# A two-round graph network kernel: counting degrees in the first aggregation, and one-hots of the edge sum made in f16 and widened on ScalarE

## The chip, the cores and the metric

The kernel runs on one NeuronCore of one Trainium2 chip. The metric is device time in microseconds (us) of one execution. The engines are PE (TensorE: matmuls, with weight loads shown apart as PEld), DVE (VectorE), ACT (ScalarE), POOL (GpSimd), and SP (SyncE, which here only issues DMAs).

## The reference, cut to what matters

There are 12,500 nodes with 64 features and 400,000 directed edges, sorted by destination, each with 64 edge features. Three aggregations over the edges are needed, one by each of these sums:

```
agg  = segment_sum(x[src], dst)              # round 0
deg  = segment_sum(ones_like(dst), dst)      # how many edges end in a node
mean = agg / maximum(deg, 1)
h    = relu(concat([x, mean]) @ W_fc + b_fc) + x @ W_res + b_res
x    = layernorm(x + h)

# twice (rounds 1 and 2), with relu between:
msg  = x[src] @ Wm + bm + edge_attr @ We + be
out  = segment_sum(msg, dst) + x @ Ws + bs

x    = layernorm(x + out)
```

The kernel uses that a sum commutes with a matrix: `segment_sum(edge_attr @ We)` is `segment_sum(edge_attr) @ We`, so the edge features are summed once, and the bias of a message counts `deg` times.

## The kernel before, in words

Nodes lie in 98 blocks of 128 (a node is a partition, its block is a column group). `acc` holds the accumulators, `early` and `union` are two large pieces of SBUF that hold different things at different stages. Semaphores order everything by hand; each engine has one instruction stream, written out per stage.

**Preparation** (0 to 612 us). DVE, POOL and PE work out from the sorted destinations which groups of 128 edges touch which block. PE transposes tables, ACT copies them out.

**First projection** (612 to 744 us, lines 549, 557, 767, 816, 1047 to 1053, 1165, 1168). `y = x @ W_fc[64:128]` for all nodes, split into three bf16 parts whose sum is y in full precision (`yparts`, 192 columns a node). It goes in 14 steps of 7 blocks. In each step SP loads 7 blocks of x, PE turns them (`turn`: one transpose a block, line 767), ACT copies the turned blocks to SBUF (line 1047), PE multiplies them with `w_y0` (7 f32 matmuls, line 816: the turned block, 64 x 128, is the stationary operand, `w_y0` with 64 columns the moving one), ACT writes the high part (line 1050), DVE the rest (line 549), ACT the middle part (line 1053), DVE the low part (line 557), and SP stores the three parts of the step to the table `y_tab` in DRAM (line 1168). SP goes through this in a fixed order: load step i+2, wait for the low part of step i, store step i, load step i+3. PE's order is turn(i), multiply(i-1). DVE's is rest(i), low(i-1).

**Round 0** (744 to 2423 us). For each of 84 destination blocks (42 loop turns of two, j = 0 and 1) a dense matrix A (nodes by 128) is built. DVE compares codes with lane numbers to one-hots of 392 and 128 columns in a ring of 16 slots (`pairs`, line 584). PE multiplies two one-hots for each of 32·K steps into one of four PSUM banks (line 855; K is 5, 3, 2 and then 1 for the last 54 blocks). ACT copies the banks into `abuf` (line 1077), and SP stores the matrix for the later rounds. Between those steps PE works off the matrix of the block before in 8 pieces (`dense`, line 836: 98 matmuls, 192 bf16 columns each), and at the end of a block it works off one group of G = 8 gathered tiles (`g_multiply`, line 829, 24 matmuls of 64 columns). Such a tile is 128 rows of `y_tab`, fetched by POOL (8 indirect DMAs, line 967). `g_stage` on ACT (line 1058) gives POOL the indices. DVE adds the results into `acc` at fixed steps of the next block (lines 614 to 628).

**Edge sum** (2423 to 3277 us, lines 670 to 703, 896, 985, 1191). The edge features are summed by destination in 728 groups of 640 edges, 8 slots in turn (`EB` = 8), 5 matmuls a group (`EG` = 5). For each group:

- SP loads 160 KB of edge features into `feats[:, h, 0, :]` (line 1191).
- POOL makes `rel_e`, the destination less the block's first node, 5 numbers a partition (line 985).
- DVE compares it with 128 lane numbers and writes 5 one-hots of 128 columns in f32 (`hot_e`, line 686).
- PE multiplies five times in f32: the one-hot is the stationary operand (128 x 128). The moving one has 128 columns, 64 of features and 64 of a constant part whose first column is 1 and the rest 0, which gives the degree (line 896).
- DVE adds 65 columns of the result to `eas` (line 693), four groups behind.

After that come the second projection with its layer norm (3280 to 3333 us) and rounds 1 and 2 (to 5300 us), which read the stored matrices back and use the same `dense` and `g_multiply`.

## Time and profile before

| | |
|---|---|
| median of 3 runs | 5319.62 us (5313.12 to 5336.09) |
| profiled execution | 5323.41 us |
| its span, first to last instruction | 5321.6 us |
| mean granted TensorE clock | 0.949 of 2.4 GHz |
| busy: PE, PEld, DVE, ACT, POOL | 4122, 3615, 3410, 1259, 2807 us |

In the profile a group of instructions is named by its line in the kernel, its engine, its operation and the tiles written and read, then its shapes (partitions x elements, type), its count, its busy time, the mean duration of one, and the idle time of the engine just before. For PE two partition numbers stand as contracted rows*output columns. An f32 matmul stands in the trace as two weight loads and two matmuls, so the 3640 matmuls of the edge sum are 7280 records. "PEclk" is the granted clock: 1.00 is 2.4 GHz, 0.50 is 1.2 GHz. "DMA share" is the mean busy share of 16 DMA engines.

### The profile page before, as it was taken

What the parts mean: (1) busy time and instruction counts of PE and PEld (TensorE: products, weight loads), DVE (VectorE), ACT (ScalarE), POOL (GpSimd) and SP (SyncE); (2) the same over time, 40 slices, a digit from 0 to 9 for tenths busy, and PEclk for the clock granted to TensorE, in tenths of its full rate; (3) what the DMA queues carried; (4) which work ended last, traced back from release to release, by engine and by line L of the source; (5) the groups of instructions that cost most, each with busy time, mean ns of one, the idle gap of its engine ahead of it and who ended that gap; (6) DMA issues with size and microseconds to landing.
All of it is one profiled execution on the core that took longest, in us unless ns stands there. A gap on an engine that the chain in (4) does not pass through costs nothing.

```text
span 5321.6 us, 129689 instructions
## 1 busy us (share of the span) xinstructions
PE 4122.3 (77%) x43406; PEld 3614.9 (68%) x43406; DVE 3410.2 (64%) x6714; ACT 1258.5 (24%) x1938; POOL 2806.7 (53%) x2985
## 2 busy tenths in 40 slices
PE   0000357888899999997999999788898868888885
PEld 0000234566667777776999998788888868888885
DVE  5995449999998888885888887433333333333334
ACT  0000223455567777771000001200000020000000
POOL 0036003243347666663444443677777777777774
PEclk9999569999999999998999999899999989999997
DMA  3014112244346665654555554788998869989985
GB/s 123 0 27 46 25 42 109 110 163 155 143 178 228 228 233 225 235 221 138 147 147 147 147 146 111 270 326 321 346 336 329 326 221 342 343 329 341 349 334 187
DMA packets 350737, 1087.02 MB, mean 204 GB/s; under 512 B 157069, under 2 KB 250260, under 8 KB 284965
## 3 DMA queue, kind: packets, MB, share of 16 engines
q1 hardware_dynamic: 281520, 977.51, 50.1%
q0 software_dynamic: 69152, 108.73, 8.2%
q8 instruction: 31, 0.51, 0.0%
q14 instruction: 34, 0.28, 0.0%
HBM read 793.76 MB, written 295.45 MB: 205 GB/s over the span
## 4 chain that ended last, share of the span: by engine, by line
PE 45%; DVE 15%; POOL 15%; issue 14%; DMA 7%; DVEq 1%; ACT 1%; SPq 0%; POOLq 0%; another core or an unknown queue 0%; ACTq 0%
PE ps L836 17%; PE ps L896 15%; POOL msg L967 14%; PE ps L855 8%; DVE union L584 5%; DMA msg<-y_tab,idx 4%; PE ps L829 2%; DVE early L426 2%; DVE early L445 2%; DVE early L433 2%; DMA abuf<-in_dst_dram 1%; POOL abuf L921 1%; DMA abuf<-x_pad 1%; PE ps L816 1%; PE ps L767 1%
## 5 line engine op out<-in xcount | busy, mean ns | idle before, releaser
L967 POOL DMA_INDIRECT msg<-y_tab,idx x2016 | 2199.3, 1091 | 1492.5 <-issue 631.4
L836 PE MATMUL ps<-union,abuf 128*128 128x192 bf16 x16464 | 1447.0, 252 | 27.9 <-DMA abuf<-a_dram 27.9
L836 PEld LDWEIGHTS ps<-union,abuf 128*128 128x128 f16 x16464 | 1404.5, 100 | 36.8 <-DMA abuf<-a_dram 28.3
L584 DVE TENSOR_TENSOR union<-lane,union 128x1568 f16<-128x1568 f16 x1984 | 1280.9, 695 | 28.4 <-PE ps L855 22.0
L1077 ACT ACTIVATE abuf<-ps 128x784 f16<-128x784 f32 x1344 | 1060.2, 822 | 595.9 <-PE ps L855 584.0
L855 PE MATMUL ps<-union 128*128 128x392 f16 x3968 | 844.6, 332 | 140.2 <-DVE union L584 126.5
L896 PE MATMUL ps<-union,abuf 128*128 128x128 f32 x7280 | 815.1, 275 | 16.8 <-DVE early L693 16.8
L896 PEld LDWEIGHTS ps<-union,abuf 128*128 128x128 f32 x7280 | 814.9, 192 | 17.2 <-DVE early L693 17.2
L836 PE MATMUL ps<-early,abuf 128*128 128x192 bf16 x8330 | 797.4, 246 | 0.0
L836 PEld LDWEIGHTS ps<-early,abuf 128*128 128x128 f16 x8330 | 708.0, 98 | 91.7 <-issue 0.3
L577 DVE TENSOR_TENSOR acc<-acc,ps 128x64 f32 x1352 | 298.7, 221 | 661.2 <-DVE acc L577 315.3
L686 DVE TENSOR_TENSOR abuf<-rel_e,lanef 128x640 f32<-128x640 f32 x728 | 598.1, 822 | 102.4 <-issue 99.4
L855 PEld LDWEIGHTS ps<-union 128*128 128x128 f16 x3968 | 307.5, 98 | 492.3 <-issue 161.2
L985 POOL TENSOR_TENSOR rel_e<-abuf,base_e 128x5 f32 x728 | 367.8, 506 | 490.1 <-DVE abuf L686 426.2
L1058 ACT ACTIVATE idx<-src_g 128x8 int32 (+1 forms) x252 | 52.2, 208 | 1753.3 <-PE ps L829 1672.1
L829 PE MATMUL ps<-msg,hot_g 128*128 128x64 bf16 x6048 | 232.8, 198 | 235.5 <-DMA msg<-y_tab,idx 128.3
L829 PEld LDWEIGHTS ps<-msg,hot_g 128*128 128x128 f16 x6048 | 211.0, 101 | 269.1 <-DMA msg<-y_tab,idx 147.3
L753 PE MATMUL ps<-ident,small 128*64 128x128 f32 x1 | 0.4, 394 | 474.2 <-DVE small L473 474.2
L566 DVE TENSOR_TENSOR hot_g<-code_g,lane 128x1024 f16<-128x1024 f16 x252 | 308.7, 1225 | 87.0 <-DVE acc L577 81.1
L651 DVE TENSOR_REDUCE part_d<-ps 128x64 f32<-128x192 f32 x168 | 60.1, 358 | 458.3 <-PE ps L836 458.3
L753 PEld LDWEIGHTS ps<-ident,small 128*64 128x64 f32 x1 | 0.1, 129 | 474.2 <-issue 474.2
L1024 ACT ACTIVATE abuf<-ps 64x896 f32<-64x896 f32 x14 | 12.6, 897 | 837.1 <-PE ps L767 837.1
(178 smaller groups left out, 1833.9 us busy)
## 6 DMA issues: line engine op xcount, KB each, us to landing
abuf<-a_dram SPq DMA_DIRECT2D x336, 1568.0 KB
a_dram<-abuf SPq DMA_DIRECT2D x84, 3136.0 KB
union<-in_edge_attr_dram SPq DMA_DIRECT2D x728, 160.0 KB, 2.2
msg<-y_tab,idx POOLq DMA_INDIRECT x2016
y_tab<-union SPq DMA_DIRECT2D x28, 336.0 KB, 2.7
abuf<-x_pad SPq DMA_DIRECT2D x28, 224.0 KB, 3.0
y_tab<-early SPq DMA_DIRECT2D x14, 336.0 KB, 2.7
x_tab<-abuf SPq DMA_DIRECT2D x14, 224.0 KB, 3.1
```

The source lines that it names most:

```text
L426: step(V.tensor_scalar(hits, last16, sc[:, 0, g:g + 1], 0.0, ALU.is_lt, ALU.add, accum_out=small[:, 5, g:g + 1]))
L566: V.tensor_tensor(hot_g[:, j * G:(j + 1) * G, :], code_g[:, bass.ds((it * 2 + j) * G, G)].unsqueeze(2).to_broadcast([P, G, P]), lane16[:, ...
L577: V.tensor_tensor(to, to, ps[:, 6 + j, k * D:(k + 1) * D], ALU.add).then_inc(s_add[r], 1)
L584: return V.tensor_tensor(to.rearrange("p s (c u) -> p s c u", u=2), lanes.unsqueeze(1).to_broadcast([P, HB, width // 2, 2]), codes[:, whic ...
L686: V.tensor_tensor(hot_e[:, h, :, :], rel_e[:, h, :].unsqueeze(2).to_broadcast([P, EG, P]), lanef[:, :].unsqueeze(1).to_broadcast([P, EG, P ...
L829: last = nc.tensor.matmul(ps[:, 6 + j, k * D:(k + 1) * D], hot_g[:, s, :], msg[:, s, c * D:(c + 1) * D], start=c == 0, stop=c == 2)
L836: last = nc.tensor.matmul(ps[:, bank, 0:3 * D], abuf[:, buffer, hi * P:(hi + 1) * P], ycols[r][:, hi, :], start=hi == 0, stop=hi == HIS - 1)
L855: nc.tensor.matmul(ps[:, w % 4, 0:WIN], hot_c[:, n, WIN:WIN + P], hot_c[:, n, 0:WIN], start=c == 0, stop=c == K - 1)\
L896: last = nc.tensor.matmul(ps[:, h, 0:2 * D], hot_e[:, h, j, :], feats[:, h, :, j * D:(j + 1) * D], start=j == 0, stop=j == EG - 1)
L967: pool.indirect_dma_start(msg[:, s, :], None, y_tab, bass.IndirectOffsetOnAxis(ap=idx[:, s:s + 1], axis=0)).then_inc(gathered[r][j], 16)
L985: nc.gpsimd.tensor_tensor(rel_e[:, h, :], flat(dst_e[:, bass.ds(grp[h], 1), :]), base_e[:, bass.ds(i * EB + h, 1)].to_broadcast([P, EG]), ...
L1077: A.activation(abuf[:, j, :].rearrange("p (h w d) -> p w h d", w=WPB, d=WD) [:, w:w + 2, :, :], ps[:, w % 4:w % 4 + 2, 0:WIN].rearrange("p ...
```

## The change

Four things change together.

1. **Degree in round 0.** Each node's row of y gets a 65th column in each of the three parts, 1.0 in the high part and 0 in the other two. Round 0's aggregation then counts the edges of each node in column 64 of `acc`, which is 65 wide now. The table of round 0 has rows of 195 bf16 numbers (390 bytes), rounds 1 and 2 have a table of their own with 192. `dense` in round 0 moves 195 columns, `g_multiply` 65. The eighth tile of a group no longer fits its PSUM bank and goes to column 256 of the bank that `dense` uses, so PE and DVE wait for one another at other places: PE begins `dense` after `gred` rather than `b_red`, and DVE waits for `gsum` before its reduction. DVE's additions sit 2·K steps later in a block.
2. **Edge sum of 64 columns.** The constant part of `feats` goes, and with it two memsets. The moving operand of the edge matmul has 64 columns.
3. **One-hots by pairs.** POOL writes each number of `rel_e` twice, in f16. DVE compares two groups at once (128 x 1280) and writes f16 to `mark_e`, laid out as in `pairs`. ACT copies that to the f32 tile `hot_e`. DVE waits for ACT (`e_hot`), ACT for DVE (`e_mark`) and PE (`e_mm`), PE for ACT.
4. **First projection by block pairs.** 7 steps of 14 blocks. Two blocks of x lie side by side and are turned together (128 x 128), and `w_y0` becomes a 128 x 128 matrix with the weights twice on its diagonal. A step still has 7 transposes and 7 matmuls. SP stores a step one step later than before.

What SP has in its stream for the first projection, before and after. `abuf<-x_pad` is a load of x, `y_tab<-early` or `y_tab65<-early` a store of a step's three parts, and b_turn, b_low, x_turn and x_low count PE's turns and DVE's low parts.

```order
L1165 DMA abuf<-x_pad 128x7x64 [waits s_xpad,s_v]
L1165 DMA abuf<-x_pad 128x7x64
L1165 DMA abuf<-x_pad 128x7x64 [waits b_turn]
L1168 DMA y_tab<-early 128x7x192 [waits b_low]
L1165 DMA abuf<-x_pad 128x7x64 [waits b_turn]
```

```order
L1240 DMA abuf<-x_pad 128x14x64 [waits s_xpad,s_v]
L1240 DMA abuf<-x_pad 128x14x64
L1240 DMA abuf<-x_pad 128x14x64 [waits x_turn] x2
L1244 DMA y_tab65<-early 128x14x195 [waits x_low]
L1240 DMA abuf<-x_pad 128x14x64 [waits x_turn]
```

Four loads stand before the first store now, three before, and each moves twice as many blocks.

What PE has in the edge loop for the first two groups, before and after. e_in counts SP's loads, e_hot the one-hots, e_add DVE's additions.

```order
L893 REGISTER_ALU [waits e_in0]
L894 ISA [waits e_hot0]
L896 MATMUL ps<-union,abuf 128x128 [waits e_add]
L896 MATMUL ps<-union,abuf 128x128 x4
L894 REGISTER_ALU [waits e_hot1,e_in1]
```

```order
L947 REGISTER_ALU [waits e_in0]
L948 ISA [waits e_hot0]
L950 MATMUL ps<-union,abuf 128x64 [waits e_add]
L950 MATMUL ps<-union,abuf 128x64 x4
L948 REGISTER_ALU [waits e_hot0,e_in1]
```

The count of matmuls is the same, the output is 64 columns wide, and two groups share one e_hot.

What DVE has in the same loop, before and then after, and last what ACT has there (nothing before). e_rel counts POOL's results.

```order
L686 TENSOR_TENSOR abuf<-rel_e,lanef 128x640 [waits e_rel0,e_mm0]
L691 ISA [waits e_mm4]
L693 REGISTER_ALU [waits e_add]
L693 ISA
L693 TENSOR_TENSOR early<-early,ps 128x65
L686 TENSOR_TENSOR abuf<-rel_e,lanef 128x640 [waits e_rel1,e_mm1]
```

```order
L730 TENSOR_TENSOR union<-rel_e,lane16 128x1280 [waits e_rel1,e_rel0,e_hot0]
L738 ISA [waits e_mm4]
L740 REGISTER_ALU [waits e_add]
L740 ISA
L740 TENSOR_TENSOR early<-early,ps 128x64
L738 REGISTER_ALU [waits e_mm5]
```

```order
L1162 UNCONDITIONAL_BRANCH
L1162 ISA
L1165 REGISTER_ALU
L1167 ACTIVATE abuf<-union 128x1280 x4
L1162 REGISTER_ALU
```

DVE's comparison for two groups has moved ahead of both additions, and ACT copies between DVE and PE.

The diff, cut to what these four parts do:

```diff
-        acc_all = sb("acc", [P, 1 + BLOCKS, D])
+        acc_all = sb("acc", [P, 1 + BLOCKS, F1])
...
-        w_y0 = sb("w_y0", [D, D])
+        w_y0 = sb("w_y0", [P, 2, D])
...
-        feats = union[:, 0:2 * EB * EG * D].rearrange("p (s o c) -> p s o c", s=EB, o=2)
+        feats = union[:, 0:EB * EG * D].rearrange("p (s c) -> p s c", s=EB)
+        mark_e = union[:, EB * EG * D:EB * EG * (D + P // 2)].bitcast(F16).rearrange("p (s j c) -> p s j c", s=EB, c=P)
...
+        def tile_ps(r, j, k):
+            if r == 0 and k == G - 1:
+                return ps[:, 5 - j, LONE:LONE + F1]
+            return ps[:, 6 + j, k * width_of[r]:(k + 1) * width_of[r]]
...
+            step(V.memset(yparts[0][:, :, :, D:F1], 0.0))
+            step(V.memset(yparts[0][:, :, 0, D:F1], 1.0))
...
-                                    part, odd = divmod(q - 8 * K, 2 * K)
+                                    part, odd = divmod(q - 10 * K, 2 * K)
...
                                         dve.wait_ge(b_used[j], it + (1 + j))
+                                        dve.wait_ge(gsum[0][1 - j], it + (1 + j))
...
-                step(V.memset(feats[:, :, 1, :], 0.0))
-                step(V.memset(feats[:, :, 1, :].rearrange("p s (j d) -> p s j d", d=D)[:, :, :, 0:1], 1.0))
...
                     for h in range(EB):
-                        dve.wait_ge(e_mm[h], i + 1)
-                        dve.wait_ge(e_rel[h], i + 1)
-                        V.tensor_tensor(hot_e[:, h, :, :], rel_e[:, h, :].unsqueeze(2).to_broadcast([P, EG, P]),
-                                        lanef[:, :].unsqueeze(1).to_broadcast([P, EG, P]), ALU.is_equal)\
-                            .then_inc(e_hot[h], 1)
+                        if h % 2 == 0:
+                            two = slice(h, h + 2)
+                            dve.wait_ge(e_hot[h // 2], i + 1)
+                            dve.wait_ge(e_rel[h], i + 1)
+                            dve.wait_ge(e_rel[h + 1], i + 1)
+                            V.tensor_tensor(mark_e[:, two, :, :].rearrange("p s j (c u) -> p (s j) c u", u=2),
+                                            rel_e[:, two, :, :].rearrange("p s j u -> p (s j) u").unsqueeze(2)
+                                            .to_broadcast([P, 2 * EG, P // 2, 2]),
+                                            lane16[:, 0:P].rearrange("p (c u) -> p c u", u=2).unsqueeze(1)
+                                            .to_broadcast([P, 2 * EG, P // 2, 2]),
+                                            ALU.is_equal).then_inc(e_mark[h // 2], 1)
...
-                        V.tensor_tensor(to, to, ps[:, b, 0:F1], ALU.add).then_inc(e_add, 1)
+                        V.tensor_tensor(to, to, ps[:, b, 0:D], ALU.add).then_inc(e_add, 1)
...
+                            for b in range(NB):
+                                last = nc.tensor.matmul(both(h, b), turned_b[h][:, b * P:(b + 1) * P],
+                                                        w_y0[:, :, :].rearrange("f c d -> f (c d)"), start=True, stop=True)
...
-                        last = nc.tensor.matmul(ps[:, bank, 0:3 * D], abuf[:, buffer, hi * P:(hi + 1) * P],
+                        last = nc.tensor.matmul(ps[:, bank, 0:3 * width_of[r]], abuf[:, buffer, hi * P:(hi + 1) * P],
...
-                                        pe.wait_ge(b_red[1 - j], it + (1 + j))
+                                        pe.wait_ge(gred[0][j], it + (1 + j))
...
                             for j in range(EG):
-                                last = nc.tensor.matmul(ps[:, h, 0:2 * D], hot_e[:, h, j, :],
-                                                        feats[:, h, :, j * D:(j + 1) * D],
+                                last = nc.tensor.matmul(ps[:, h, 0:D], hot_e[:, h, j, :],
+                                                        feats[:, h, j * D:(j + 1) * D],
                                                         start=j == 0, stop=j == EG - 1)
...
+                    act.wait_ge(s_v, mark["zeros_e"])
+                    with act.Fori(0, ESTEPS // EB) as i:
+                        for h in range(0, EB, 2):
+                            act.wait_ge(e_mark[h // 2], i + 2)
+                            act.wait_ge(e_mm[h], i + 1)
+                            act.wait_ge(e_mm[h + 1], i + 1)
+                            A.activation(hot_e[:, h:h + 2, :, :], mark_e[:, h:h + 2, :, :], ACT.Copy)\
+                                .then_inc(e_hot[h // 2], 1)
...
+                if r == 0:
+                    for i in range(-2, XITER):
+                        if i + 2 < XITER:
+                            h = i % 2
+                            if i >= 0:
+                                sp.wait_ge(x_turn, i + 1)
+                            sp.dma_start(x_pairs[h].rearrange("p b (u d) -> p (b u) d", u=2),
+                                         rows[:, x_blocks(i + 2), :]).then_inc(x_in[h], 16)
+                        if i >= 1:
+                            sp.wait_ge(x_low, i)
+                            sp.dma_start(y_rows[:, x_blocks(i - 1), :], ycols[0][:, x_blocks(i - 1), :]).then_inc(y_st, 16)
```

## Rows read from the trace of the kernel before

**Rows 1.** Windows: stretch, its length; PE, PEld, DVE, ACT, POOL busy; PEclk, DMA share, GB/s.

```profile
612.00:744.00 132.00, 64.46 (x294) 55.02 (x294) 16.64 (x30) 27.13 (x43) 0.00 (x0) 0.53 0.23 56
1310.00:2425.00 1115.00, 1054.99 (x10400) 768.45 (x10397) 966.72 (x1925) 810.91 (x1098) 672.93 (x514) 1.00 0.56 210
2462.00:3277.00 815.00, 815.00 (x7280) 814.91 (x7280) 671.61 (x1458) 0.00 (x0) 366.15 (x722) 1.00 0.51 145
```

**Rows 2.** The page, costliest groups: edge sum, and dense matmuls of round 0.

```profile
L896 PE MATMUL ps<-union,abuf 128*128 128x128 f32 x7280 | 815.1, 275 | 16.8 <-DVE early L693 16.8
L896 PEld LDWEIGHTS ps<-union,abuf 128*128 128x128 f32 x7280 | 814.9, 192 | 17.2 <-DVE early L693 17.2
L836 PE MATMUL ps<-early,abuf 128*128 128x192 bf16 x8330 | 797.4, 246 | 0.0
```

**Rows 3.** The timeline of weight loads: start, us, then the group.

```profile
621.59 1.63 PEld L816 LDWEIGHTS ps<-w_y,abuf 64*128 64x128 f32 x14 [0.20 <-issue]
630.45 3.06 PEld L816 LDWEIGHTS ps<-w_y,abuf 64*128 64x128 f32 x14 [0.38 <-issue]
734.94 6.05 PEld L816 LDWEIGHTS ps<-w_y,abuf 64*128 64x128 f32 x28 [0.38 <-issue]
3290.89 1.64 PEld L786 LDWEIGHTS ps<-w_in,abuf 65*128 65x128 f32 x14 [1.33 <-ACT abuf L1024]
```

**Rows 4.** The windows view of short stretches; the granted clock stands third from the end.

```profile
621.50:623.50 2.00, 1.86 (x16) 1.63 (x14) 0.58 (x1) 1.01 (x2) 0.00 (x0) 1.00 0.00 0
735.47:738.88 3.41, 3.41 (x18) 3.41 (x17) 0.07 (x1) 1.14 (x3) 0.00 (x0) 0.50 0.00 0
738.88:742.29 3.41, 2.30 (x11) 2.11 (x10) 1.58 (x3) 1.37 (x3) 0.00 (x0) 0.50 0.36 101
2448.95:2462.00 13.05, 0.00 (x0) 0.00 (x1) 8.44 (x7) 0.00 (x0) 1.64 (x7) 0.50 0.34 101
2462.57:2465.98 3.41, 3.41 (x18) 3.41 (x17) 3.41 (x9) 0.00 (x0) 2.36 (x6) 0.50 0.06 8
2465.98:2469.40 3.42, 3.42 (x33) 3.42 (x32) 2.43 (x6) 0.00 (x0) 0.93 (x4) 0.99 0.42 128
```

**Rows 5.** The lines view by shape: what ACT, DVE and POOL operations cost.

```profile
L584 DVE TENSOR_TENSOR union<-lane,union 128x1568 f16<-128x1568 f16 x992 | 963.0, 971 | 28.4 <-PE ps L855 22.0
L686 DVE TENSOR_TENSOR abuf<-rel_e,lanef 128x640 f32<-128x640 f32 x728 | 598.1, 822 | 102.4 <-issue 99.4 <-POOL rel_e L985 3.0
L693 DVE TENSOR_TENSOR early<-early,ps 128x65 f32 x728 | 159.8, 219 | 40.8 <-issue 35.4 <-PE ps L896 0.5
L1047 ACT ACTIVATE abuf<-ps 128x896 f32<-128x896 f32 x28 | 25.7, 917 | 6.7 <-PE ps L767 6.6
```

**Rows 6.** The timeline of one step of the first projection.

```profile
702.02 1.70 PE L767 MATMUL ps<-ident,abuf 128*64 128x128 f32 x7 [5.43 <-DMA abuf<-x_pad]
703.65 3.25 PE L816 MATMUL ps<-w_y,abuf 64*128 64x64 f32 x14
...
706.94 0.54 ACT L1050 ACTIVATE early<-ps 128x448 bf16<-128x448 f32 x1 [2.27 <-PE ps L816]
...
707.51 0.62 DVE L549 TENSOR_TENSOR abuf<-ps,early 128x448 f32<-128x448 f32 x1 [9.16 <-ACT early L1050]
708.05 0.61 DVE L557 TENSOR_TENSOR early<-abuf,early 128x448 bf16<-128x448 f32 x1
708.70 0.36 SPq L1168 DMA_DIRECT2D y_tab<-early  x1
709.10 0.56 SPq L1165 DMA_DIRECT2D abuf<-x_pad  x1
...
712.57 1.70 PE L767 MATMUL ps<-ident,abuf 128*64 128x128 f32 x7 [5.67 <-DMA abuf<-x_pad]
```

**Rows 7.** The waits view, 1310 to 2425 us: who waited for whom, us, times, longest.

```profile
PEld ps L855 <- ACT abuf L1077: 95.1, 280, 1.9
PE ps L855 <- DVE union L584: 34.8, 115, 1.5
```

More of the change, by code:

```diff
@@ L326, in gnn_program @@
         HALVES = NITER // 2
+        XITER = HALVES
+        x_blocks = lambda i: slice(i * 2 * NB, (i + 1) * 2 * NB)
         assert NITER % 2 == 0
@@ L1046, in _ @@
                             act.wait_ge(b_prod, k)
-                        A.activation(turned_b[h][0:rows, :], turned_ps(h, rows), ACT.Copy).then_inc(b_turned, 1)
+                        A.activation(turned_b[h], turned_ps(h, P), ACT.Copy).then_inc(b_turned, 1)
                     if 0 <= i < NITER:
```

243 lines of the change are left out of this document (148 added, 95 removed).

## Prediction

> **What bounds the kernel now.** I read the windows by stage first, to see which engine fills which stage. In the edge sum [rows 1] PE is busy 815.0 of 815.0 us, while DVE has 671.6, POOL 366.2, ACT nothing, and the DMA engines are at 0.51. So only PE's own pace counts there. In the first projection no engine fills its stage: PE has 64.5 of 132 us, ACT 27.1, DVE 16.6, which is the mark of a chain of latencies. In round 0 from 1310 us on PE has 1055 of 1115 us and DVE 967.
>
> Then the page's groups for the edge sum [rows 2]: 7280 records of weight loads in 814.9 us, so one record begins every 0.112 us, and matmuls (815.1 us) run beside the loads at the same pace. The question that decides the case is which of the two sets this 0.112 us, because the change halves the columns that a matmul moves and leaves the stationary operand at 128 x 128 in f32. The weight-load timeline answers it [rows 3]: at full clock (1.00, first of [rows 4]) 14 loads with 64 moving columns take 1.63 us, and 14 loads with 128 moving columns take 1.64 us. Half the columns buy 0.01 us in 1.64. The pace is that of the loads.
>
> Last the clock. Before the edge sum PE stands still for 13.05 us and the granted clock is 0.50, that is 1.2 GHz [rows 4].
>
> **Part 1, the edge sum: what 64 columns do at full clock.** 7280 records x 0.112 us = 815 us, as before, less at most 7280 x 0.01/14 = 5 us. Take 3 us of gain.
>
> The Trainium skill, "TensorE: Matmul & The Clock Gate", section "LDWEIGHTS (loading the stationary operand)", says the same of the cause: a load takes P/1.2 ns with P its columns, so 107 ns for 128, whatever moves afterwards. By that figure alone 7280 records would take an estimated 777 us, some 35 us less than by the rows. I go by the rows.
>
> **Part 2, the clock in the edge sum.** Two stretches of [rows 4] stand side by side. From 2462.57 to 2465.98 PE is busy throughout (3.41 of 3.41 us) with 128 moving columns at clock 0.50, and the next stretch has 0.99. From 735.47 to 738.88 PE is just as busy (3.41 of 3.41), loads and all, with 64 moving columns at clock 0.50, and the next stretch has 0.50 again, though PE worked on for 2.30 us of it. Both begin a record at the same distance. What differs is how long columns move: 128 columns fit between two records, so 64 fill about half of that (estimate from these rows). The edge loop after the change does what PE did at 735 us, for 728 groups on end, and it starts at 1.2 GHz as before: of the idle stretch only some 2 us go (part 5). So I expect the clock to stay at 0.50 through the whole edge sum. One thing is not the same: line 816 contracts 64 partitions, the edge sum 128.
>
> The price: from 735.47 to 738.88 17 records are touched in 3.41 us, so one begins every 3.41/16 = 0.213 us. The 28 loads of [rows 3] give 6.05/28 = 0.216 with the tail of the last, the 14 give 3.06/14 = 0.219. I take 0.213: 7280 x 0.213 = 1551 us, which is 736 us more than 815. Upper end 7280 x 0.219 = 1594 us; lower end, if the clock rises after all, 810 us.
>
> The Trainium skill, same page, section "What's actually happening", says that the gate follows how busy PE has been and that activity releases the throttle. Taken at its word, an engine that loads weights without pause is busy and would be at 2.4 GHz. The row at 735 us speaks against that reading, the one at 2462 us for it.
>
> **Part 3, the other engines in the edge sum.** Per pair of groups PE now takes 20 x 0.213 = 4.3 us (2.2 at full clock). ACT copies 128 x 1280: 0.917 us are 896 columns [rows 5], so 1280 x 0.917/896 = 1.3 us. DVE compares 1280 in f16 in pairs: 0.971 x 1280/1568 = 0.8 us, where two of 0.822 stood, and adds twice 0.2 us. POOL has 366/728 = 0.5 us a group; even if DVE's f16 form held it up by all its 0.8 us, it would need 1.8 us a pair. Load, comparison, copy and matmul lie in a chain, but four groups of lead cover it: the chain from an addition over the comparison and the copy to the matmul is some 0.3 + 0.8 + 1.3 + 0.3 us = 2.7 us against 4.3. So 0 us. Without this cover (PE at an ideal half) ACT would set the pace with 1.4 us a pair.
>
> **Part 4, the first projection.** Before: 14 steps in 132 us; in the timeline [rows 6] one step lasts 712.57 - 702.02 = 10.55 us. It is a loop: load (709.10 to 712.57, 3.5), turn 1.6, multiply 3.3, high part 0.5, rest 0.6, low part 0.6, store and load issue 0.4. SP issues a load only behind the store that waits for the low part. After: 7 steps, and since a store stands one step later, two loads fall into one turn of the loop. The terms of that turn: SP 0.4, load of 448 KB 5.0, turn 1.7, multiply 3.3 (still 14 records, now 128 columns, same pace by [rows 3]), high part 0.9, rest and low part 1.1 each (twice the columns of 0.62), some 0.7 between: 14.2 us for two steps. Walked through, the low parts come about 20, 25, 34, 39, 48, 50 and 53 us after the first load. I take 56 us, so 132 - 56 = 76 us gained. The bounds: the load as short as now (3.5) and part of the matmuls at full clock, 44 us; the load twice as long, 69 us: 63 to 88 us gained. What is late next is the store's landing, before POOL's first gather, which round 0 hides, since the first blocks wait for DVE.
>
> **Part 5, round 0 and small things.** `dense` moves 195 columns instead of 192: 797.4 us x 3/192 = 12 us over all, of which the blocks where DVE sets the pace hide a part. PE's waits for ACT (95.1 us) and DVE (34.8) in the later blocks [rows 7] are cover too. DVE's additions and reductions grow by 1 in 64, under 2 us in all. The moved waits (`gred` for `b_red`, `gsum` earlier) find their event past, because DVE makes the one-hots that PE needs next only after it has passed them; they sit in front of DVE's next comparisons, so if one were late, PE's ring of 16 would run dry. A gathered row is 390 bytes instead of 384; nothing in the trace has such rows, so its bounds are -1 and +35 us, and I take 0 to 2. Together round 0: +10 us (+2 to +45). Two short memsets before the first projection: +1 us. Before the edge loop DVE saves some 3 us of memsets and the chain gets ACT's first copy of 1.3 us: -2 us. Strides of 65 in the later rounds: 0.
>
> **The sum**, against the profiled execution of 5323.4 us: 5323.4 + 736 (clock) - 76 + 10 + 1 - 2 = 5992 us, leaving out the 3 us of part 1, which belong to the full clock. That execution lies 4 us above the median of the runs, so the forecast is 5988 us.
>
> **The rivals.**
>
> - *The clock rises in the edge sum.* If loads count as work, or if 128 partitions do what 64 did not at 735 us, PE is at 2.4 GHz within a few us as at 2465.98, and the stage is 812 us. Then 5319.6 - 3 - 76 + 10 + 1 - 2 = 5250 us, faster by 1.3%. This is the case on the other side; it decides at the first few us of the edge loop, for a clock that has risen finds the same work from then on. For it: PE has no pause there at all. Against it: [rows 4] at 735.47. By the skill's figure for a load it would be some 35 us less, an estimate of 5215 us.
> - *The loads don't bind.* If 64 columns did shorten a record, ACT's 1.4 us a pair would set the pace: 364 x 1.4 = 510 us, so 305 us less, 4945 us. Against it: 1.63 beside 1.64 us [rows 3].
> - *The rows of 390 bytes cost much.* If every other block's moving operand, which now starts 2 bytes off a multiple of 4, cost half as much again, 797.4 x 0.25 = 200 us come on top of the forecast: 6190 us. No row shows such an operand, either way.
>
> **How the numbers follow.** Clock stays low 0.80, clock rises 0.14, loads don't bind 0.03, odd rows 0.03. The first's own range is 5950 (projection 88 gained, round 0 +2, and some rise of the clock) to 6060 us (0.219 a record and round 0 +45); it holds nearly all of its 0.80, so the range is 5950 to 6060 us. What a measurement can tell from no change here is 0.5%, 27 us. Faster by more 0.17, within 0.01, slower by more 0.82.
>
> **What would show it.** In the changed profile the matmul of the edge sum has 64 columns, 7280 records, and some 1550 us of weight loads; the windows over that stage have PEclk 0.50 from end to end; DVE and ACT wait for PE. The first projection takes 50 to 60 us, with its steps two by two. `dense` of round 0 is 1.5% longer. I am wrong if PEclk is 1.00 after the first few us of the edge loop; in that case the stage is as long as before and the total near 5250. If records come closer than 0.11 us at full clock, then the load isn't the bound.

## The result and the profile after

The changed kernel takes 6001.92 us (median of 8 runs, 5988.97 to 6016.79), the kernel before 5320.49 us beside it (8 runs, 5313.12 to 5336.09). The ratio is 1.128, with a 95% interval of 1.126 to 1.129: slower by 12.8%. The profiled execution took 6018.46 us; its span is 6016.6 us.

Where the 695.0 us between the two spans lie, stage by stage:

| stage | before | after | difference | forecast |
|---|---|---|---|---|
| preparation | 612.4 | 623.1 | +10.7 | +1 (memsets) |
| first projection | 131.6 | 58.2 | -73.4 | -76 |
| round 0 | 1679.5 | 1689.2 | +9.7 | +10 |
| prelude of the edge sum | 38.6 | 36.8 | -1.7 | -2 |
| edge sum | 815.1 | 1553.3 | +738.2 | +736 |
| second projection, rounds 1 and 2 | 2044.5 | 2055.9 | +11.4 | 0 |

The forecast of a stage is what the prediction's terms give for it. About 2 us of the preparation's 10.7 are the change's: by DVE's timeline 9.6 us pass from the start of the memset of `acc` to that of the next long one, 7.5 before, with the two short memsets between. The rest is no effect that can be told, since the length of this stage varies between profiled executions: 612.4 and 617.7 us in two with the preparation of the kernel before, 613.7 to 623.1 us in seven with the changed one.

First the windows over the stages and over short stretches after the change (length; PE, PEld, DVE, ACT, POOL busy; granted clock, DMA share, GB/s).

```profile
623.00:681.00 58.00, 25.87 (x147) 24.63 (x147) 14.81 (x15) 18.47 (x21) 0.00 (x0) 0.68 0.93 112
1247.00:2372.00 1125.00, 1068.48 (x10390) 805.55 (x10388) 959.43 (x1922) 810.04 (x1097) 648.42 (x513) 1.00 0.56 209
2407.00:3960.00 1553.00, 1552.67 (x7278) 1552.68 (x7279) 436.33 (x1092) 461.68 (x364) 131.92 (x720) 0.50 0.28 76
2407.00:2410.50 3.50, 3.17 (x15) 3.18 (x16) 1.46 (x5) 2.72 (x3) 1.62 (x6) 0.50 0.01 2
2410.50:2420.00 9.50, 9.50 (x47) 9.50 (x46) 2.45 (x6) 2.54 (x2) 0.73 (x4) 0.50 0.29 79
2600.00:2800.00 200.00, 200.00 (x940) 200.00 (x939) 56.51 (x141) 59.77 (x47) 17.15 (x94) 0.50 0.28 77
3960.00:4040.00 80.00, 68.09 (x320) 63.83 (x320) 46.55 (x79) 24.37 (x35) 17.42 (x18) 0.50 0.21 47
```

The third row answers to the last of [rows 1]. PE is as full there as it was, with no gap in 1553 us, and yet the clock is 0.50 (1.2 GHz) from end to end. The fourth and fifth answer to the last two of [rows 4]: with 128 moving columns the clock stood at 0.99 in the second stretch, with 64 it still has 0.50. In the sixth, 939 records in 200 us are 213 ns each. DVE, ACT and POOL have less to do in a longer stage: 436, 462 and 132 us of 1553.

The page's slices of the granted clock, after and then before, show the same at one glance: eleven slices at 0.5, where the kernel before has a single one, in its preparation.

```profile
PEclk9998799999999998555555555559999998999997
```

```profile
PEclk9999569999999999998999999899999989999997
```

The page's costliest groups after the change, which answer to [rows 2] and [rows 5]:

```profile
L950 PE MATMUL ps<-union,abuf 128*128 128x64 f32 x7280 | 1553.3, 421 | 15.6 <-DVE early L740 15.6
L950 PEld LDWEIGHTS ps<-union,abuf 128*128 128x128 f32 x7280 | 1553.1, 333 | 15.8 <-DVE early L740 15.8
L889 PE MATMUL ps<-early,abuf 128*128 128x195 bf16 x8330 | 828.7, 248 | 0.0
L1167 ACT ACTIVATE abuf<-union 128x1280 f32<-128x1280 f16 x364 | 462.8, 1271 | 1093.6 <-DVE union L730 1093.6
L1039 POOL TENSOR_TENSOR rel_e<-abuf,base_e 128x10 f16 x728 | 133.8, 205 | 1445.9 <-DVE union L730 1392.9
L740 DVE TENSOR_TENSOR early<-early,ps 128x64 f32 x728 | 161.1, 221 | 1018.0 <-PE ps L950 1007.5
L730 DVE TENSOR_TENSOR union<-rel_e,lane 128x1280 f16<-128x1280 f16 x364 | 299.4, 823 | 95.1 <-issue 92.3
```

The two PE groups have the count they had, and nearly twice the busy time. All that PE waited for in the edge stage are the 15.6 us ahead of its first matmul. The other engines' idle times run in a circle that ends at PE: ACT waits for DVE's comparisons (1093.6 us), DVE for PE (1007.5 us).

### The profile page after: what moved, and what is told of

Read it like the earlier page. It is cut to its first block, busy times and chain, and to the rows that moved or that the text cites. A ratio compares the mean times of both kernels' runs of the same rounds, so it can differ in the third digit from the quotient of the medians.

```text
span 6016.6 us, 129686 instructions
## 1 busy us (share of the span) xinstructions
PE 4868.9 (81%) x43259; PEld 4392.1 (73%) x43259; DVE 3171.3 (53%) x6337; ACT 1712.1 (28%) x2281; POOL 2542.3 (42%) x2985
## 4 chain that ended last, share of the span: by engine, by line
PE 50%; POOL 16%; DVE 13%; issue 12%; DMA 6%; DVEq 2%; ACT 1%; another core or an unknown queue 0%; POOLq 0%; SPq 0%; ACTq 0%
PE ps L950 26%; POOL msg L1021 15%; PE ps L889 12%; PE ps L908 9%; DVE union L628 4%; DMA msg<-y_tab,idx 3%; DVE early L455 2%; DVE early L474 2%; DVE early L462 1%; PE ps L881 1%; POOL abuf L975 1%; DMA abuf<-in_dst_dram 1%; PE ps L833 1%; PE ps L814 1%; DMA abuf<-x_pad 1%
## 5 line engine op out<-in xcount | busy, mean ns | idle before, releaser
L1021 POOL DMA_INDIRECT msg<-y_tab,idx x2016 | 2169.2, 1076 | 1454.2 <-ACT idx L1130 639.0
L950 PE MATMUL ps<-union,abuf 128*128 128x64 f32 x7280 | 1553.3, 421 | 15.6 <-DVE early L740 15.6
L950 PEld LDWEIGHTS ps<-union,abuf 128*128 128x128 f32 x7280 | 1553.1, 333 | 15.8 <-DVE early L740 15.8
L889 PE MATMUL ps<-early,abuf 128*128 128x195 bf16 x8330 | 828.7, 248 | 0.0
L1167 ACT ACTIVATE abuf<-union 128x1280 f32<-128x1280 f16 x364 | 462.8, 1271 | 1093.6 <-DVE union L730 1093.6
L1039 POOL TENSOR_TENSOR rel_e<-abuf,base_e 128x10 f16 x728 | 133.8, 205 | 1445.9 <-DVE union L730 1392.9
L740 DVE TENSOR_TENSOR early<-early,ps 128x64 f32 x728 | 161.1, 221 | 1018.0 <-PE ps L950 1007.5
L621 DVE TENSOR_TENSOR acc<-acc,ps 128x64 f32 (+1 forms) x1352 | 300.6, 222 | 659.0 <-DVE acc L621 317.1
L881 PE MATMUL ps<-msg,hot_g 128*128 128x64 bf16 (+1 forms) x6048 | 246.1, 198 | 224.9 <-DMA msg<-y_tab,idx 183.0
L730 DVE TENSOR_TENSOR union<-rel_e,lane 128x1280 f16<-128x1280 f16 x364 | 299.4, 823 | 95.1 <-issue 92.3
## 6 DMA issues: line engine op xcount, KB each, us to landing
y_tab<-early SPq DMA_DIRECT2D x7, 682.5 KB, 10.2
```

Source lines behind the costliest of these rows:

```text
L621: V.tensor_tensor(to, to, tile_ps(r, j, k).unsqueeze(1), ALU.add).then_inc(s_add[r], 1)
L730: V.tensor_tensor(mark_e[:, two, :, :].rearrange("p s j (c u) -> p (s j) c u", u=2), rel_e[:, two, :, :].rearrange("p s j u -> p (s j) u") ...
L740: V.tensor_tensor(to, to, ps[:, b, 0:D], ALU.add).then_inc(e_add, 1)
L881: last = nc.tensor.matmul(tile_ps(r, j, k), hot_g[:, s, :], msg[:, s, c * width_of[r]:(c + 1) * width_of[r]], start=c == 0, stop=c == 2)
L889: last = nc.tensor.matmul(ps[:, bank, 0:3 * width_of[r]], abuf[:, buffer, hi * P:(hi + 1) * P], ycols[r][:, hi, :], start=hi == 0, stop=hi ...
L950: last = nc.tensor.matmul(ps[:, h, 0:D], hot_e[:, h, j, :], feats[:, h, j * D:(j + 1) * D], start=j == 0, stop=j == EG - 1)
```

## The experiments

**1. Make the moving operand wide again, and nothing else.** Four of the five matmuls of a group move 128 columns: their own 64 and the next 64 in memory, whose results land in PSUM columns that nobody reads. Load count, one-hots and waits stay; the order of the five changes.

```diff
-for j in range(EG):
-    last = nc.tensor.matmul(ps[:, h, 0:D], hot_e[:, h, j, :], feats[:, h, j * D:(j + 1) * D],
-                            start=j == 0, stop=j == EG - 1)
+for n, j in enumerate((0, EG - 1, *range(1, EG - 1))):
+    wide = D if j == EG - 1 else 2 * D
+    last = nc.tensor.matmul(ps[:, h, 0:wide], hot_e[:, h, j, :], feats[:, h, j * D:j * D + wide],
+                            start=n == 0, stop=n == EG - 1)
```

> The changed kernel, but four of the five matmuls of an edge group move 128 columns: their own 64 and the 64 of the next matmul's features, whose sums nobody reads. The fifth moves 64. DVE, ACT, POOL and the loads are those of the changed kernel. Theory (too few moved columns keep the clock at 1.2 GHz): PEclk is near 1.00 through the edge sum, its PE time falls from 1553 to about 815 us, and the total is 5250 to 5275 us. Rival (something else in the new edge loop slows PE, such as ACT standing in the chain or writing beside PE's reads): the edge sum stays near 1553 us and the total near 6000 us.

Measured: 5260.02 us (4 runs, 5247.03 to 5262.62), ratio to the kernel before 0.988, interval 0.984 to 0.991. The windows of the edge stage and of the second projection behind it:

```profile
2399.00:3214.00 815.00, 814.98 (x7276) 814.99 (x7277) 428.06 (x1090) 459.85 (x363) 131.24 (x720) 1.00 0.49 145
3214.00:3272.00 58.00, 39.46 (x300) 35.40 (x299) 43.87 (x77) 21.39 (x31) 17.40 (x18) 0.88 0.25 56
```

Twice the columns in four of five matmuls, and the stage is 738 us shorter. So with the new loop, the width of the moving operand decides; the one-hots by pairs on ScalarE and the new waits cost nothing that shows, even at full clock, where a pair of groups takes 2.2 us rather than 4.3.

**2. The same from the other side.** The kernel before, with 64 moving columns in its edge matmuls; it leaves out the degree. Its f32 one-hots, its 8 slots and its projection stay.

```diff
-last = nc.tensor.matmul(ps[:, h, 0:2 * D], hot_e[:, h, j, :], feats[:, h, :, j * D:(j + 1) * D],
+last = nc.tensor.matmul(ps[:, h, 0:D], hot_e[:, h, j, :], feats[:, h, 0, j * D:(j + 1) * D],
```

> The kernel before, where the edge matmul moves only the 64 feature columns and DVE adds 64; the degree is left out (taken as 1), so the mean of round 0 is not the reference's. One-hots stay in f32 on DVE. Theory: the halved columns alone make the slowdown, edge sum near 1553 us, PEclk 0.50, total 6045 to 6080 us. Rival (the f16 one-hots, the pairs or ACT are needed for it): edge sum near 815 us, total near 5320 us.

Measured: 6063.09 us (one run). Its page:

```profile
L896 PE MATMUL ps<-union,abuf 128*128 128x64 f32 x7280 | 1553.3, 421 | 16.9 <-DVE early L693 16.9
L896 PEld LDWEIGHTS ps<-union,abuf 128*128 128x128 f32 x7280 | 1553.1, 333 | 17.2 <-DVE early L693 17.2
```

The same 1553.3 us to a tenth as in the changed kernel, with everything else as in the kernel before but DVE's additions, which are 64 wide. Width alone is enough to lose the clock. The same page shows what POOL's unchanged operation costs when DVE is busy for less of the stage:

```profile
L985 POOL TENSOR_TENSOR rel_e<-abuf,base_e 128x5 f32 x728 | 200.3, 276 | 1382.4 <-DVE abuf L686 1327.7
```

In the kernel before it took 506 ns.

**3. Give the edge sum a high clock to begin with.** 70 f16 matmuls of 384 columns (nobody reads their results) fill PE's pause ahead of the edge loop. The edge matmuls keep 64 columns.

```diff
+for _ in range(70):
+    nc.tensor.matmul(ps[:, 0, P:4 * P], lane16[:, 0:P], lane16[:, 0:3 * P], start=True, stop=True)
```

> The changed kernel, with 70 matmuls of 384 f16 columns into an unused part of PSUM between PE's last transposes and the edge loop, where PE stands idle for some 13 us. The edge loop is untouched (64 columns). Theory with a memory (a clock that has risen is kept by less work than it takes to raise it): PEclk stays 1.00 through the edge sum, which takes 812 to 818 us, total 5250 to 5280 us; it would also show that 64 columns are no faster than 128 at full clock. Rival (64 columns are too few at either level): the clock falls back within some us of the loop's start and the total stays near 6000 us. Rival (loads don't bind at full clock): edge sum well under 800 us.

Measured: the four executions took 5252.43, 6016.02, 5247.46 and 5991.90 us, with mean clocks 0.96, 0.83, 0.96 and 0.84; a median of such a set says nothing. The profiled one is the first. Its burst, the first stretch of the edge loop and 200 us inside it, and then the groups of its page:

```profile
2381.70:2394.80 13.10, 13.09 (x70) 7.36 (x70) 7.64 (x7) 1.36 (x2) 1.92 (x8) 0.87 0.34 100
2395.00:2398.50 3.50, 3.50 (x33) 3.50 (x33) 2.01 (x5) 2.23 (x2) 1.62 (x6) 1.00 0.19 51
2600.00:2800.00 200.00, 200.00 (x1793) 200.00 (x1793) 105.27 (x270) 113.88 (x90) 32.66 (x180) 1.00 0.50 146
```

```profile
L952 PEld LDWEIGHTS ps<-union,abuf 128*128 128x128 f32 x7280 | 813.0, 192 | 0.3 <-DVE early L740 0.3
L952 PE MATMUL ps<-union,abuf 128*128 128x64 f32 x7280 | 813.1, 275 | 0.0
```

This is the missing piece of the picture. Work that never raised the clock in 1553 us keeps it at 1.00 for 813 us once it is there. It also measures 64 columns at full clock over the whole stage: 813.1 us against 815.1 of [rows 2]. Half the columns are worth 2 us, so the columns don't set the pace. The weight loads are busy for 813.0 of the 813.1 us, which fits a pace set by them; no run has the same f32 matmuls without their loads.

**4. A longer burst**, 110 of the same matmuls, to see whether the two lengths came from the hand-over or from the loop.

```diff
-for _ in range(70):
+for _ in range(110):
```

> As the run with 70 f16 matmuls of 384 columns ahead of the edge loop, with 110 of them. Theory: whether the edge sum runs at full clock is decided by the clock that the burst hands over; a 64-column edge sum keeps full clock once it has it. The burst of 70 handed it over in some executions and not in others. If the longer burst hands it over always, every execution lasts 5250 to 5270 us (the 40 more matmuls cost 6.4 us at full clock, 384 columns / 2.4 GHz = 160 ns each), granted clock 0.96. Rival: 64 columns sit at the edge of what keeps the clock, and it falls at some later moment by chance, whatever the burst: then some executions are still at 5990 to 6020.

Measured: 5272.07, 5286.08, 5269.80 and 5286.40 us, clocks 0.95 to 0.96; ratio 0.991 (0.988 to 0.993). The kernel before took 5333.51 us on that chip, 13 us more than beside experiment 1, so the ratio is the number to compare. All four kept the high clock, as the theory of the hand-over says; had the clock fallen by chance somewhere in the loop, one would expect lengths between 5300 and 5980 us, and none of the eight executions of experiments 3 and 4 has one. Why two executions of experiment 3 were long isn't seen in a trace: the profiled one was short.

The lengths reach 16 us beyond the 5270 us that the theory allowed. Its profiled execution is 20 us longer than that of experiment 3: 7 us of them lie in the prelude, where the 40 more matmuls stand (43.2 us against 36.2), and 11.4 us behind the edge sum (2054.0 us against 2042.6). Its edge sum and its second projection:

```profile
2403.00:3216.00 813.00, 813.00 (x7282) 812.94 (x7280) 426.96 (x1088) 457.52 (x361) 129.55 (x714) 1.00 0.51 145
3220.00:3290.00 70.00, 63.27 (x294) 59.19 (x294) 41.58 (x71) 21.61 (x32) 15.56 (x16) 0.50 0.18 42
```

After an edge sum at 1.00, PE pauses for 4.7 us, the clock falls to 0.50, and it stays there through the second projection, as in the changed kernel.

**5. Take the f32 weight loads away.** The f16 one-hots go to PE as DVE writes them, and the features are split into an f16 high part (ACT) and an f16 rest (made by POOL, in two of eight groups by DVE). A group is ten f16 matmuls of 64 columns.

```diff
-for j in range(EG):
-    last = nc.tensor.matmul(ps[:, h, 0:D], hot_e[:, h, j, :], feats[:, h, j * D:(j + 1) * D], ...
+for n in range(2 * EG):
+    j, u = divmod(n, 2)
+    last = nc.tensor.matmul(ps[:, h, 0:D], mark_e[:, h, j, :], halves[:, h, u, j * D:(j + 1) * D], ...
...
-A.activation(hot_e[:, h:h + 2, :, :], mark_e[:, h:h + 2, :, :], ACT.Copy).then_inc(e_hot[h // 2], 1)
+A.activation(halves[:, h, 0, :], feats[:, h, :], ACT.Copy).then_inc(e_hi, 1)
...
+nc.gpsimd.tensor_tensor(halves[:, h, 1, :], feats[:, h, :], halves[:, h, 0, :], ALU.subtract)
```

> The edge sum in f16: the one-hots go to TensorE as they are written (no widening on ScalarE), and the features are split into an f16 high part (ScalarE) and an f16 rest (GpSimd, or VectorE for a part), so a group has ten f16 matmuls of 64 columns in place of five f32 matmuls with two weight loads each. Theory: the f32 weight loads are what sets the pace of the edge sum (2 per matmul, about 213 ns each at 0.50 clock), so without them the edge stage falls from 1553 us to 600 to 680 us, bound by VectorE's and GpSimd's work of 0.8 to 0.9 us a group of 728, even if the granted clock stays 0.50; total 5060 to 5140 us. Rival: a matmul of 64 columns costs the same at any type at this clock (213 ns for each of 14560): then the edge stage stays near 1553 us and the total near 6000.

Measured: 5217.24 us (4 runs, 5211.80 to 5224.48), ratio 0.979 (0.977 to 0.981). The edge stage lasts 762 us from its first addition to its last, against 1555 us in the changed kernel. 200 us of it, and some rows of its timeline (start, us, then the group):

```profile
2600.00:2800.00 200.00, 119.39 (x1920) 104.67 (x1920) 148.22 (x336) 89.24 (x191) 200.00 (x334) 0.50 0.55 157
```

```profile
2396.83 0.20 POOL L1048 TENSOR_TENSOR rel_e<-abuf,base_e 128x10 f16 x1 [50.73 <-issue]
...
2398.04 1.25 DVE L733 TENSOR_TENSOR union<-rel_e,lane 128x1280 f16<-128x1280 f16 x1 [3.53 <-POOL rel_e L1048]
2398.57 0.94 POOL L1048 TENSOR_TENSOR rel_e<-abuf,base_e 128x10 f16 x2
...
2399.42 1.24 PE L959 MATMUL ps<-abuf,union 128*128 128x64 f16 x20 [14.62 <-DVE early L747]
```

Twenty f16 matmuls in 1.24 us are 62 ns each, at a clock of 0.50, where one f32 record takes 213 ns: the rival is out. Even at the low clock PE is busy for only 119 of 200 us, so it isn't what bounds the stage now. Both operands change their type here, so the weight loads' share in the gain isn't separated from the matmuls' own. The stage fell less than I had expected (762 us, not 600 to 680; 5217 us in all, not 5060 to 5140), because POOL is now full (200.00 of 200): its subtraction of 10 numbers takes 0.20 us alone and 0.94 us for two while DVE's two-input f16 comparison runs, and DVE's comparison beside it takes 1.25 us (0.82 in the changed kernel).

**6. Align the rows of the first round's table.** A row of 195 numbers takes 448 bytes, in SBUF and in DRAM, instead of 390. Stores and gathers move all 448, and one more memset (2.4 us, in the preparation) clears the padding.

```diff
-YW, YW0 = BLOCKS * 3 * D // 2, BLOCKS * 3 * F1 // 2
+PITCH = 224
+YW, YW0 = BLOCKS * 3 * D // 2, BLOCKS * PITCH // 2
...
-y_tab = [nc.dram_tensor(f"y_tab{w}", [NPAD, 3 * w], BF16).ap() for w in (F1, D)]
+y_tab = [nc.dram_tensor(f"y_tab{n}", [NPAD, n], BF16).ap() for n in (PITCH, 3 * D)]
```

> The table rows of the first round padded from 195 to 224 values (390 to 448 bytes) in SBUF and in DRAM; 195 columns are still computed. Theory: rows of 390 bytes are what makes the seven table stores slow (10.2 us each for 682.5 KB, against 2.7 us for 336 KB before); with 448-byte rows a store lands in 5 to 6 us, the first projection falls from 58 to about 50 us, and the dense matmuls go from 86.4 to 85.2 ns, total 5985 to 6000 us. Rival: the store's time goes by its bytes or rows however they are cut: it stays at 10 us or more, and the projection at 58 us or above; total within 5 us of the changed kernel's 6002.

Measured: 6000.86 us (4 runs, 5994.19 to 6013.66), ratio 1.126 (1.123 to 1.128). The stores of the first projection (KB each, median us to landing) from the pages of the kernel before, the changed kernel and this one, and this one's first projection as a window:

```profile
y_tab<-early SPq DMA_DIRECT2D x14, 336.0 KB, 2.7
```

```profile
y_tab<-early SPq DMA_DIRECT2D x7, 682.5 KB, 10.2
```

```profile
y_tab<-early SPq DMA_DIRECT2D x7, 784.0 KB, 5.3
622.50:671.00 48.50, 23.56 (x147) 22.40 (x147) 14.85 (x16) 18.67 (x22) 0.00 (x0) 0.75 0.67 148
```

15% more bytes land in half the time, the DMA share falls from 0.93 to 0.67, and the projection from 58.2 to 48.4 us, as the theory had it. The changed kernel's profiled execution is at the long end here: over the seven profiled executions with 390-byte rows in DRAM the stores take 8.6 to 11.3 us and the projection 53.2 to 58.2, over the three with 448-byte rows 5.3 us and 48.4 to 48.5, so the gain is 5 to 10 us. The first round keeps its 1689.4 us, although its dense matmuls got faster (84.2 ns apart rather than 86.4, read from the last 98; 813.3 us busy rather than 828.7). PE waits 8.1 us for gathered rows from 1310 to 2360 us instead of 2.6, which is a part of it. So the gain is real in its stage and hardly to be told in the total (ratios 1.128 and 1.126, whose intervals overlap).

**7 and 8. What makes round 0 longer.** Two variants, one run each. In the first, only the SBUF rows are 196 numbers apart, so that each moving operand starts on a multiple of 4 bytes; in the second, the dense matmuls also move 192 of the 195 columns (the sum of the last three is left out).

```diff
-YW, YW0 = BLOCKS * 3 * D // 2, BLOCKS * 3 * F1 // 2
+YW, YW0 = BLOCKS * 3 * D // 2, BLOCKS * (3 * F1 + 1) // 2
```

```diff
-last = nc.tensor.matmul(ps[:, bank, 0:3 * width_of[r]], abuf[...], ycols[r][:, hi, :], ...
+last = nc.tensor.matmul(ps[:, bank, 0:3 * D], abuf[...], ycols[r][:, hi, 0:3 * D], ...
```

> The changed kernel with the rows of round 0's table 196 numbers (392 bytes) apart in SBUF instead of 195, so that every block's moving operand in dense starts at a multiple of 4 bytes; 195 columns move as before and the table in DRAM is unchanged. In the changed kernel 98 such matmuls on end take 8.63 us, in the kernel before (192 columns) 8.09; three more columns account for 0.12. Theory (a start 2 bytes off a multiple of 4 costs the other 0.42): 8.2 us for the 98, total 5985 to 6000 us. Rival (the odd count of columns or the odd row length costs): still 8.6 us, total as the changed kernel.

> The changed kernel with SBUF rows of the first round's table 196 values apart, and its dense matmuls moving 192 of the 195 columns, so the last three columns (the degree among them, in part) are left out of the dense sum. Read is the length of round 0: 1679.5 us in the kernel before, 1689.2 in the changed one, 1685.5 with rows 196 apart and 195 columns. Theory: the wider dense matmuls make the whole growth; with 192 columns (82.5 ns apart) round 0 lasts 1679 to 1682 us. Rival: part of the growth comes from the moved additions and waits or from the 65-column multiplies of the gathered tiles; then it stays at 1684 us or above. The total is 5995 to 6010 us either way.

Measured: 6007.09 and 5992.64 us in all. Round 0 takes 1679.5 us in the kernel before, 1689.2 in the changed one, 1685.5 with rows 196 apart and 1681.3 with 192 columns as well. The pages' rows of the two:

```profile
L889 PE MATMUL ps<-early,abuf 128*128 128x195 bf16 x8330 | 818.3, 247 | 0.0
```

```profile
L889 PE MATMUL ps<-early,abuf 128*128 128x192 bf16 x8330 | 797.3, 246 | 0.0
```

Of the 31.3 us that `dense` gained in busy time (828.7 against 797.4 in [rows 2]), rows 390 bytes apart rather than 392 make 10.4, and 195 columns rather than 192 make 21.0. The theory of the first variant holds in small part: a row distance of 392 was to bring the last 98 matmuls down by 0.42 us, and it brings 0.12 (85.2 ns apart, down from 86.4); its total, 6007.09 us, lies above the 5985 to 6000 that were expected, that of the second just under its 5995. And with 448 bytes (experiment 6) the same 195 columns are 84.2 ns apart, so part of what is put to the three columns also goes by where the rows lie.

For the length of round 0 the variants give 3.7 and 4.2 of the 9.7 us, and leave 1.8. These are differences of single executions: with the same code in this stage, the kernel before and experiment 2 have 1679.5 and 1677.3 us, the changed kernel and four versions with its round 0 have 1686.9 to 1689.2. So the moved waits and the wider additions cost nothing that can be told. Nor is the split firm: experiment 6 took 15.4 us of busy time from `dense`, and its round 0 got no shorter.

The stores tell something too. Both variants still write rows of 390 bytes, 390 bytes apart in DRAM, but from SBUF rows that start at multiples of 4 bytes, and their stores take 9.0 us to land, within the 8.6 to 11.3 of the others. So it isn't the start off a multiple of 4 in SBUF that makes these stores slow.

**9. The two mends together**, 128 columns (experiment 1) and rows of 448 bytes (experiment 6).

> The two mends together: four of five edge matmuls move 128 columns (the upper 64 are thrown away), and the first round's table rows are padded to 448 bytes. Theory: the effects add, since they lie in stages that do not overlap: edge sum at full clock, 815 us; first projection 48 us rather than 58; so about 10 us below the version with the 128-column matmuls alone, whose ratio to the kernel before was 0.988: here 0.984 to 0.988. Rival: the shorter projection is given back in the first round, whose start waits for something else: the ratio stays at 0.988 or above.

Measured: 5259.22 us (4 runs, 5254.32 to 5287.06), ratio 0.990 (0.987 to 0.994). In its trace the projection takes 48.4 us, but the preparation 624.7 us against 618.5 in experiment 1, 2.4 of them for the memset of the padding. By the limit that I had set (0.988 or above) the rival is met, and its mechanism, round 0 giving back what the projection gained, isn't seen: round 0 takes 1689.6 us against 1688.6. The projection's gain between these two (55.4 to 48.4 us) is below what this comparison resolves.

**10. The best version of the two ideas**: experiment 5 with DVE taking three rests of eight, and rows of 448 bytes.

```diff
-DVE_LOW = (2, 6)
+DVE_LOW = (1, 4, 6)
```

> The f16 edge sum with VectorE taking the f16 rest of three of eight groups rather than two, and the table rows of the first round padded to 448 bytes. Theory: in the f16 edge sum GpSimd was busy for the whole stage (200.00 of 200 us) and set its pace of 1.04 us a group; with five of eight rests on it, not six, its work falls by 0.98/8 = 0.12 us a group, so the edge stage falls from 758 us to about 680, with VectorE (74 per cent busy before) at 85 to 90 per cent; the projection falls to 48 us; total 5120 to 5140 us by the clock of the profiled run, ratio 0.960 to 0.968. Rival: GpSimd and VectorE slow each other (128x10 subtraction of GpSimd took 376 ns here against 205 ns in the changed kernel), so more work on VectorE makes GpSimd's slower still and the stage stays above 730 us: ratio 0.972 or more.

Measured: 5171.47 us (4 runs, 5164.20 to 5181.84), ratio 0.973 (0.971 to 0.975): it beats both kernels, the one before by 2.7%. The edge stage fell from 762 to 725 us, not to 680. The lines view of POOL's two operations, experiment 5 and then this one:

```profile
L1056 POOL TENSOR_TENSOR abuf<-union,abuf 128x320 f16<-128x320 f32 x546 | 534.6, 979 | 0.0
L1048 POOL TENSOR_TENSOR rel_e<-abuf,base_e 128x10 f16 x728 | 267.0, 376 | 50.7 <-issue 50.7
```

```profile
L1059 POOL TENSOR_TENSOR abuf<-union,abuf 128x320 f16<-128x320 f32 x455 | 467.1, 1027 | 0.1
L1051 POOL TENSOR_TENSOR rel_e<-abuf,base_e 128x10 f16 x728 | 288.3, 410 | 52.2 <-issue 51.1
```

91 subtractions at 979 ns less would be 89 us; POOL's busy time fell by 46, because each remaining operation got longer (979 to 1027 ns, 376 to 410). Both theories hold in part: work moves off POOL, and the rest of POOL's operations got slower as DVE took more. The ratio, 0.973, is what the rival had named (0.972 or more), the stage lies between the two limits.

## Why the prediction was right, step by step

The forecast was 5988 us in the range 5950 to 6060; the median is 6001.92. Against its own profiled execution the sum gave 5992 us and the trace shows 6018.46.

- **Part 1, the loads set the pace: right in what follows from it.** 64 columns at full clock take 813.1 us for the stage (experiment 3), 2 us under 815.1 where I had taken 3. Shown is that the columns don't set the pace; that the loads do is argued from their being busy throughout.
- **Part 2, the clock stays at 0.50: right, and it is the whole of the loss.** 213.4 ns a record (1553.3/7280) stand against my 0.213 us. The reading of [rows 4], that the width of the moving operand and not the presence of work made the difference, was an argument from two stretches that also differed in partitions; experiments 1 and 2 change the width (experiment 1 also the order of the five) and move the clock each way. The Trainium skill's page "TensorE: Matmul & The Clock Gate", section "What's actually happening", has the clock follow how busy PE was. In the sense of the profile's busy time that isn't so here: 1552.67 of 1553.00 us busy at 0.50.
- **The rival "the clock rises": wrong in its condition, right in its price and in its second half.** Its 5250 us were what the executions of experiments 1 and 3 that have the high clock took (5247 to 5263 us). Its sentence that a risen clock finds the same work from then on doesn't save the change, but experiment 3 shows it to be enough once something else raises the clock.
- **Part 3, the other engines hidden: right in the sum, sizes off for POOL.** ACT's copy is 1.27 us (forecast 1.3), DVE's pair 0.82 us (0.8). POOL's operation fell from 506 to 205 ns where I had allowed for a growth to 1.8 us a pair. Most of that fall isn't the new form's doing: experiment 2 keeps the old form and has 276 ns. POOL and DVE slow each other where both are busy much of the time, in the kernel before (DVE 671.61 of 815 us) as in experiments 5 and 10.
- **Part 4, first projection: right to 3 us, by luck.** 73.4 us gained, forecast 76. I had one loop of 14.2 us for two steps with the load and the arithmetic in it, and 56 us for the stage. Without slow stores the stage takes 48.4 us (experiment 6), so that loop was some 8 us too long, and the stores' 5 to 10 us, which it lacks, made up for it. In the trace DMA bounds it, with a share of 0.93; the store of 390-byte rows, which I had left out of the loop, takes 10.2 us to land, and holds up the load behind it. PE's timeline in the changed kernel, two of its steps:

```profile
651.23 1.76 PE L814 MATMUL ps<-ident,abuf 128*128 128x128 f32 x7 [12.96 <-DMA abuf<-x_pad]
652.77 3.19 PE L849 MATMUL ps<-w_y,abuf 128*128 128x128 f32 x14
659.73 1.76 PE L814 MATMUL ps<-ident,abuf 128*128 128x128 f32 x7 [3.76 <-DMA abuf<-x_pad]
```

  The wait of 12.96 us for a load is the mark of it. I had put the risk of 390-byte rows on the gather, where they cost nothing that shows (POOL's gathers 856.0 us in round 0 before, 842.6 in experiment 8); experiment 6 finds it in the store, 5 to 10 us.
- **Part 5, round 0: right at 9.7 us for 10.** `dense` gained 31 us busy rather than my 12: proportion to the columns gives 1.3 ns a matmul, and it was 3.9 (82.5 to 86.4 ns between the last 98 of each). Round 0 grew by a third of that: PE's busy time in it rose by 25.5 us (1527.87 to 1553.35) and the stage by 9.7, so PE stood idle for less. That DVE sets part of the pace, as the prediction had it, would explain this, but no run shows it. Two sizes were off and the sum hit: that is luck too.
- **The rival "rows of 390 bytes cost much"**: such an effect exists, but at 1.2 ns a matmul of 82.5, averaged over blocks of which every other starts off a multiple of 4 bytes, and not half as much again for these.
- **What was not in the sum**: the clock behind the edge sum. In the second projection PE takes turns between transposes and f32 matmuls that move 128 columns and contract 65 rows. In the changed kernel's profiled execution it stays at 0.50 to its end (last of the windows after), and the stage takes 71.4 us from the end of the edge sum to DVE's last full step rather than 54.8. That is 16.6 us; rounds 1 and 2 are 5.2 us shorter in that execution, so 11.4 us are seen. The low clock isn't simply handed down by the edge sum, though. Experiment 4 has it after an edge sum at 1.00, and experiment 5 comes from an edge sum at 0.50 and is at 1.00 within 10 us:

```profile
3170.00:3210.00 40.00, 31.85 (x261) 28.67 (x260) 35.12 (x61) 16.66 (x25) 13.99 (x15) 1.00 0.28 64
```

  Six of the twelve profiled executions have the stage at 0.50 throughout: all five with an f32 edge sum at 0.50, and experiment 4. So a link to the slow edge sum isn't ruled out, but it is neither needed nor enough. In all twelve PE pauses for 4 to 6 us before the stage. The 11.4 us and the preparation's 9.7 beyond the forecast are 21 of the 26 us between sum and trace.

Left open: what decides in the second projection whether the clock rises, and which engine exactly sets round 0's length when both `dense` and the gathers change.

## What to carry to other kernels

A PE that the profile shows busy throughout may run at half its clock: read the granted clock of each stage beside the busy time, and before making a moving operand narrower, ask what keeps the clock up. Where the columns don't set the pace, fewer of them buy nothing (2 us of 815 here) and can cost 738. What shortened this stage was f16 operands in two parts (815 to 762 and 725 us, at a clock of 0.50), until POOL was full. A change of a row's length shows its price where the rows are stored, so look at each DMA that carries them, not at the largest one alone.

## What the runs showed that I had not expected

- The clock of the 64-column f32 edge sum is kept at either level: 1553 us at 0.50 after a pause, 813 us at 1.00 after a burst of wide matmuls.
- Stores of 390-byte rows moved 682.5 KB in 10.2 us (8.6 to 11.3 over seven executions), of 384-byte rows 336 KB in 2.7 us, of 448-byte rows 784 KB in 5.3 us. The Trainium skill, "DMA: Bandwidth & Descriptors", section "Specifications", gives 512 bytes as the least for full rate; all three are below it, so that limit doesn't tell them apart, and these runs don't say whether the length or the start of a row in DRAM matters; a start off a multiple of 4 in SBUF alone doesn't (9.0 us in experiments 7 and 8 without it).
- The distance of the moving operand's rows shows in bf16 matmuls of 195 columns: 86.4 ns apart at 390 bytes (every other start 2 bytes off a multiple of 4), 85.2 at 392, 84.2 at 448. With 192 columns they are 82.5 ns apart, at 384 bytes and at 392 alike.
- A POOL subtraction of 128 x 10 in f16 took 205 ns in the changed kernel, where DVE was busy for 28% of the stage, 204 ns in experiment 1 with 53%, and 376 to 410 ns where DVE was busy for three quarters of it (its two-input f16 comparisons alone for 42%). One of 128 x 5 in f32 took 506 ns beside a DVE busy for 82%, and 276 ns beside one busy for 45%.
- The second projection ran at 0.50 throughout or mostly at 1.00 with the same instructions, and the clock of the edge sum before it alone didn't decide which.
